# Attention products two key tiles behind, in an uneven order over two key tiles, with a ring of 12

**Profile.** How to read it: one execution, slowest core, us unless ns; L and a number is a source line. 1 busy time by engine, 2 the same in 40 slices (tenths; PEclk the granted TensorE clock), 3 DMA queues, 4 the chain that set the end, 5 groups by cost and what they waited for, 6 DMA issues and landing times.

```text
span 1140.9 us, 17292 instructions
## 1 busy us (share of the span) xinstructions
PE 954.9 (84%) x5729; PEld 449.2 (39%) x5730; DVE 823.5 (72%) x1285; ACT 710.0 (62%) x1434; POOL 259.3 (23%) x415
## 2 busy tenths in 40 slices
PE   7798736943689999999999999999999999994493
PEld 4375326922233333333333333333333333343393
DVE  5775723652989888888889889888889888123263
ACT  4453524731047777777777877777777877763271
POOL 3700833426920000044000044000000000002443
PEclk9998968976569999999999999999999999996697
DMA  8600192229900000051000043000000000000123
GB/s 246 91 1 1 23 93 60 58 74 214 121 9 1 1 2 1 1 53 26 1 1 1 1 45 34 1 1 1 1 1 2 1 1 1 2 1 31 55 67 91
DMA packets 56313, 40.36 MB, mean 35 GB/s; under 512 B 17456, under 2 KB 49072, under 8 KB 55728
## 3 DMA queue, kind: packets, MB, share of 16 engines
q0 software_dynamic: 26944, 18.29, 11.8%
q1 hardware_dynamic: 29296, 21.12, 7.4%
HBM read 21.09 MB, written 13.67 MB: 30 GB/s over the span
## 4 chain that ended last, share of the span: by engine, by line
PE 73%; DVE 10%; POOL 7%; DMA 3%; issue 3%; ACT 3%; SPq 0%; DVEq 0%; ACTq 0%; POOLq 0%
PE psum L1029 24%; PE psum L1041 21%; PE psum L954 10%; PE psum L690 4%; PE psum L701 4%; DVE halves L1114 3%; PE psum L349 3%; POOL qk_rows L1263 3%; POOL sorted_in L861 3%; PE psum L301 1%; ACT probs L1202 1%; DVE stats L227 1%; PE psum L287 1%; DMA q_rows<-osb 1%; PE psum L274 1%
## 5 line engine op out<-in xcount | busy, mean ns | idle before, releaser
L1202 ACT ACTIVATE probs<-psum 128x512 f32<-128x512 f32 x1024 | 535.6, 601 | 214.1 <-PE psum L1029 213.3
L1114 DVE TENSOR_REDUCE halves<-psum 128x2 f32<-128x1024 f32 x512 | 603.7, 1218 | 84.0 <-PE psum L954 82.8
L1029 PE MATMUL psum<-qk_rows 64*128 64x512 f32 x1024 | 361.1, 449 | 10.5 <-ACT probs L1202 9.6
L954 PE MATMUL psum<-qk_rows 64*128 64x512 f32 x1024 | 309.9, 470 | 32.9 <-DMA qk_rows<-k_rows 16.1
L1029 PEld LDWEIGHTS psum<-qk_rows 64*128 64x128 f32 x1024 | 163.3, 186 | 330.4 <-ACT probs L1202 300.8
L1041 PE MATMUL psum<-probs,VCUR 128*9 128x512 f32 x2048 | 269.5, 598 | 1.4 <-ACT probs L1202 0.2
L954 PEld LDWEIGHTS psum<-qk_rows 64*128 64x128 f32 x1024 | 129.8, 193 | 73.0 <-DVE halves L1114 34.5
L1277 POOL DMA_DIRECT2D qk_rows<-shift_parts x32 | 18.4, 605 | 571.5 <-DVE shift_parts L1131 559.0
L274 PE MATMUL psum<-ones 128*128 128x512 bf16 x69 | 26.5, 556 | 85.4 <-DMA sorted_in<-arena,dest 48.8
L1263 POOL DMA_DIRECT2D qk_rows<-q_rows x128 | 73.9, 812 | 19.5 <-DMA q_rows<-osb 19.4
L842 ACT ACTIVATE probs<-probs 128x512 f32<-128x512 f32 x48 | 30.2, 629 | 60.6 <-DVE probs L785 60.4
(11 more groups left out here) (162 smaller groups left out, 662.2 us busy)
## 6 DMA issues: line engine op xcount, KB each, us to landing
qk_rows<-q_rows POOLq DMA_DIRECT2D x128, 32.0 KB, 3.5
qk_rows<-k_rows POOLq DMA_DIRECT2D x16, 256.0 KB, 8.1
sorted_in<-osb SPq DMA_DIRECT2D x2, 1548.0 KB, 16.6
arena<-sorted_in SPq DMA_DIRECT2D x48, 64.5 KB, 1.8
W<-w SPq DMA_DIRECT2D x1, 2048.0 KB, 8.8
XT<-y_rows SPq DMA_DIRECT2D x8, 256.0 KB, 3.7
k_rows<-osb SPq DMA_DIRECT2D x4, 512.0 KB, 5.6
qk_rows<-zero_rows POOLq DMA_DIRECT2D x16, 128.0 KB, 3.4
```

Of the source, the lines that this page charges most:

```text
L954: mm = nc.tensor.matmul(bank(3 + 2 * (slot % 2) + r), QS[rows_of(j, KFULL), at_q:at_q + P], KS[rows_of(j, KFULL), at_k:at_k + BANK], start ...
L1029: nc.tensor.matmul(bank(i % 3), KS[rows_of(j, KFULL), at_k:at_k + P], QS[rows_of(j, KFULL), at_q:at_q + BANK], start=True, stop=True).then ...
L1114: nc.vector.tensor_reduce(halves[:, 2 * slot:2 * slot + 2], bank(3 + 2 * (slot % 2), 2).rearrange("p (r n) -> p r n", r=2), AX.X, ALU.max) ...
L1202: nc.scalar.activation(probs[:, slot * BANK:(slot + 1) * BANK], bank(i % 3), ACT.Exp, scale=SCALE).then_inc(s["exp_done"], 1)
```

**Starting point.**

| | us |
|---|---|
| median of 3 runs | 1146.82 (1143.25 to 1149.45) |
| profiled execution, own time | 1142.68 |
| its span | 1140.9 |
| TensorE matmul busy | 954.9 (84%) |
| VectorE busy | 823.5 (72%) |
| ScalarE busy | 710.0 (62%) |

**Reference program.**

```python
q = einsum('bsd,ed->bse', x, Wq) + bq      # k and v in the same way
q = q.reshape(b, s, 16, 8).transpose(0, 2, 1, 3)
scores = einsum('bhqd,bhkd->bhqk', q, k) / sqrt(8)
attn = softmax(scores, axis=-1)
out = einsum('bhqk,bhkd->bhqd', attn, v)
out = out.transpose(0, 2, 1, 3).reshape(b, s, 128)
x = x + (out @ Wo.T + bo)
```

**Modification.**

```diff
-RING = 8
+RING = 12
...
-                    slot = (kt * GH + j) % RING
+                    slot = (n * STEPS + kt * GH + j) % RING
...
-                for kt in range(KEY_TILES):
-                    slot = slots_before(kt)
-                    fill = [at for at in range(slot, slots_before(kt + 1))
...
-                    scores(n, kt, 0)
-                    scores(n, kt, 1)
-                    if fill:
-                        maxima_at(fill[0])
-                    if turn:
-                        values_before()
-                    scores(n, kt, 2)
-                    if not turn:
-                        values_before()
-                    scores(n, kt, 3)
-                    if turn:
-                        turn_on_tensor(pe, s, n + 1, next_maxima)
-                    for at in fill[1:]:
-                        maxima_at(at)
-                    if not maxima:
-                        output_step(pe, s, kt)
+                for first in range(0, KEY_TILES, 2):
+                    slot = slots_before(first)
+                    fill = [at for at in range(slot, slots_before(first + 2))
...
+                    scores(n, first, 0)
+                    values_of(first - 2)
+                    for at in fill[0:1]:
+                        maxima_at(at)
+                    scores(n, first, 1)
                     if not turn:
-                        values_before()
...
+                        for at in fill[1:2]:
+                            maxima_at(at)
+                    scores(n, first, 2)
+                    scores(n, first, 3)
                     if turn:
                         turn_on_tensor(pe, s, n + 1, next_maxima)
+                        for at in fill[1:2]:
+                            maxima_at(at)
+                    values_of(first - 1)
+                    if not maxima:
+                        output_step(pe, s, first)
+                    scores(n, first + 1, 0)
+                    scores(n, first + 1, 1)
+                    for at in fill[2:3]:
+                        maxima_at(at)
+                    scores(n, first + 1, 2)
+                    scores(n, first + 1, 3)
+                    for at in fill[3:]:
                         maxima_at(at)
                     if not maxima:
-                        output_step(pe, s, kt)
+                        output_step(pe, s, first + 1)
...
+            values(UNITS - 1, KEY_TILES - 2)
             values(UNITS - 1, KEY_TILES - 1)
...
-                    slot = i % RING
+                    slot = (n * STEPS + i) % RING
...
-                    if i == GH - 1 and n > 0:
+                    if i == GH + 1 and n > 0:
                         keep_outputs(n - 1)
```

More of the change, by code:

```diff
@@ L1052, in slots_before, with maxima_at, values_of @@
                     return AHEAD + 2 * kt - late * max(catch_up - kt, 0) // catch_up
-                for kt in range(KEY_TILES):
-                    slot = slots_before(kt)
-                    fill = [at for at in range(slot, slots_before(kt + 1))
+                def maxima_at(at):
+                    max_matmuls(pe, s, n + 1 + at // SLOTS, at % SLOTS)
+                def values_of(kt):
+                    if kt >= 0:
+                        values(n, kt)
+                    elif n > 0:
+                        values(n - 1, KEY_TILES + kt)
```

**Effect.** New time over old: 1.0105, so slower.

The changed kernel takes 1160.33 us (median of 4 runs, 1158.81 to 1163.56) against 1148.13 us (4 runs, 1143.25 to 1150.88) for the kernel before in the same comparison. The ratio is 1.0105, 95% interval 1.0065 to 1.0145: slower by about one per cent. Of the 25 executions of the kernel before that stand beside the first four experiments, four were in a slower state (1156.75 to 1159.33 us) and are left out there; the other 21 have a median of 1146.14 us (1139.24 to 1156.06).

What follows compares the result with a forecast made beforehand. A loop of latencies through TensorE and ScalarE, not one engine's work, bounds the kernel. Common rounds add 4 to 17 us, unit ends 7, the turn about nothing: together 11 to 24, less overstatement, giving 1158 us (1125 to 1178).

Steps and rivals of the forecast that it cites:

- The loop: Common rounds of two tiles: scores, exponentials and V take 5.2 to 5.3 us against 5.16, adding 4 to 17 us.
- the stretch from s0 to the second V group: Part of a common round: 0.43 + 0.97 + 0.34 + 0.48 + 0.3 to 0.4 us.
- The other stretch: Rest of a common round, from the second V group to the next s0: 0.97 + 0.53 + 1.09 + 0.08 us.
- The unit's end: s0 waits for the last exponential, about 1.0 us later, V right behind: 0.5 us more, 7 us over 15 units.
- The turn: At the turn in each unit: costs about the same as before.
- The other side: In the loop, s0 need not wait for the second exponential; VectorE becomes the bound, near 1120 us; faster given 0.29.

Runs made afterwards that it cites:

- the first four experiments: Changed kernel, banks counted through units, 1140.55 us; kernel before, same edit, 1134.24; changed kernel, V ahead of turn, 1149.19; old order, V two tiles behind, ring 12, 1156.55.

**Why the prediction was right.**

**The main cause.** The changed kernel is slower because its new order leaves a V group of 0.97 us at two points where TensorE has just waited, and so feeds ScalarE late, once at each unit's end and once at each turn. Most units take 44.10 us against 43.17, 0.93 more: 0.50 of it at the unit's end, 0.35 at the turn, and 0.08 spread over the eight rounds of two key tiles. With the three banks of the scores counted on through the units, so that the wait at a unit's end is gone, a unit fell to 43.12 us (kernel 1140.55 us); the same edit in the old order took a unit only from 43.17 to 42.65. With V put ahead of the turn alone, a unit fell to 43.30 (kernel 1149.19 us). The larger distance and the ring are not the cause: in the old order of one key tile they left a tile at 2.58 us. (That kernel took 1156.55 us, but TensorE's clock fell behind 14 of its 16 turns in the profiled run; without these stretches its unit takes 43.16 us.)

**The loop.** The prediction said that a loop of scores, exponentials and V bounds a round, that the change takes V off the wait for fresh exponentials but leaves it between two scores, and that the new round sums to 5.2 to 5.3 us against 5.16, 4 to 17 us in all. (From its own figures, 0.04 to 0.14 us over 110 rounds, that is 4 to 15.) The mechanism was right: with the V products over half of the columns a round fell from 5.17 to 4.59. The size was too large: the changed round takes 5.17 us, so common rounds add about 1 us in all. The mis-sized term is the stretch from s0 to the second V group, taken as 0.43 + 0.97 + 0.34 + 0.48 + 0.3 to 0.4 = 2.5 to 2.6 us; the trace has 706.64 to 709.17, 2.53. The other stretch, taken as 0.97 + 0.53 + 1.09 + 0.08 = 2.67, has 709.17 to 711.82, 2.65. The sum comes out at or just under its lower end. ScalarE idles 0.75 us behind s0, where 0.86 was forecast.

**The unit's end.** Said: s0 waits about 1.0 us longer, V right behind it, 0.5 more a unit, 7 us. Measured: the gap between V groups is 4.11 us against a usual 3.08, so 1.03 over the usual where it was 0.53, 7.5 us over 15. Taking the wait away saved 0.98 us a unit in the new order and 0.52 in the old one. This step was right in mechanism and size.

**The turn.** Said: it costs about the same, with no working. It cost 1.49 us over common rounds against 1.14, some 5 us in all. This step failed: it put at nothing that V(first-1) now stands behind TensorE's wait of 1.02 us for the last maxima, with the next scores behind V, where the old order had V ahead of that wait. Putting V ahead of the turn saved 0.80 us a unit.

**What was not in the sum.** Behind the last turn, mostly the unit without maxima, 3.6 us are lost (173.5 before, 177.1 after). Of these, 3.1 lie ahead of the start of the last V group (54.9 us from the last turn before, 58.0 after); in the old order with V two tiles behind that stretch took 55.8, so most of it goes with the new order, but no run took it apart further. Two stretches at the lower clock cost 3.1 us in the profiled execution, while the ends of the series and the time before the first turn gave back about 4.5. So the total of 1158 us lay near 1160.33 partly by luck: the common rounds had been priced too high, the turn and the last unit at nothing, and the two errors cancelled.

**The other side.** The strongest way to a faster kernel was that the loop opens and VectorE becomes the bound. In the changed kernel s0 is still released by ScalarE (it starts at 706.64, right behind the end of the second of the exponentials that start at 705.51), and VectorE idles 0.45 us in a round. The loop did not open. It does when V is made shorter: with V over half of the columns VectorE was busy for 20.00 of 20 us, and the kernel, with half of its outputs left out, took 1092.89 us in its one run.

**What to carry to other kernels.**

Before moving consumers further behind their producers, look at how long they wait now: the V products' matmuls waited 1.4 us in the whole kernel, so more distance and more buffers had nothing to win, and what counted was how long each group held the engine, which takes its work in program order (0.97 us between two scores). Behind every place where that engine waits (a unit's end, a turn), issue first what feeds the starved engine, and put long blocks of work ahead of the wait: at the turn that was worth 0.80 us a unit. Where a wait is stricter than the buffers need, as the one at a unit's end was, take it away: that was worth 0.98 us a unit here and 0.52 in the old order, which with this edit alone ran at 1134.24 us, the fastest of the complete kernels. A round that repeats tells nothing of these places; time them by themselves.

**What was not expected of the hardware.**

Short waits can be followed by a fall of TensorE's clock from 2.4 to 1.2 GHz (granted clock 1.00 to 0.50). In the changed kernel this followed a unit's end in two units. The timeline around one of them, and the table of windows:

```profile
768.84 0.47 PE L1029 MATMUL psum<-qk_rows 64*128 64x512 f32 x1 [0.83 <-ACT probs L1214]
769.23 1.90 PE L1041 MATMUL psum<-probs,VCUR 128*9 128x512 f32 x8
...
772.32 1.57 ACT L1214 ACTIVATE probs<-psum 128x512 f32<-128x512 f32 x3 [2.38 <-PE psum L1029]
```

```profile
768.00:769.00 1.00, 0.17 (x2) 0.18 (x1) 1.00 (x2) 0.69 (x2) 0.00 (x0) 1.00 0.00 0
769.00:770.00 1.00, 1.00 (x5) 0.13 (x8) 0.27 (x1) 0.60 (x1) 0.00 (x0) 0.61 0.07 16
770.00:771.00 1.00, 1.00 (x8) 0.00 (x0) 0.00 (x0) 0.00 (x0) 0.00 (x0) 0.50 0.00 0
771.00:772.00 1.00, 1.00 (x8) 0.83 (x6) 0.10 (x1) 0.00 (x0) 0.00 (x0) 0.50 0.00 0
772.00:773.00 1.00, 1.00 (x9) 0.43 (x9) 1.00 (x1) 0.68 (x2) 0.00 (x0) 0.69 0.00 0
```

TensorE was nearly idle for the microsecond before (0.17 us busy); the V group then took 1.90 us, the gap to the next one was 3.67 in place of 2.10, and ScalarE idled 2.38 us. The same wait in the other units, as at 724.74, had no fall behind it. In the old order with V two tiles behind, a fall came behind 14 of 16 turns, at 1.21 us each. With V for two heads of four it came at the end of every third unit, four times in all, and the kernel before had one too, at 925.9 us, in a unit that took 43.35 us in place of 43.17. What makes it come in one unit and not in another was not isolated.
